# A packed copy for the counting products, units one block later, and fewer filler products in a time-warping kernel

## The diff under test

Four parts. (1) ScalarE no longer writes the sign of each ring row beside the ring for products that read ring and signs together; it copies the changed byte of each ring row, as a number, into `hist`, with the 64 steps of one column side by side, in two buffers. The products read this copy twice (a broadcast) and one more product adds a constant to the second sum; both sums are scaled and rounded alike. (2) The walk no longer waits for the counting products of the block before; at the start of a block it waits for the copy of the block before the last. The ring is written one row further on, so that a block's rows lie together. (3) A unit comes one block later, and the last two both on block 1; a stage's row sums and the first matrix of the next stage stand at the end of the stage's last block, behind that block's unit. (4) The fillers after each unit and around the first three row sums are gone. Besides, the additions of the first sequence wait only for the first sequence's units (by count).

```diff
-UNIT_AT = {STAGE_BLOCK[u // B] - u % B: u for u in range(EARLY)}
+UNITS_AT = {}
+for _u in range(EARLY):
+    UNITS_AT.setdefault(max(STAGE_BLOCK[_u // B] - 1 - _u % B, 1), []).append(_u)
...
-        both = part(reg_b, 22720, 2 * pitch, "p (q t w) -> p q t w", FP16, q=2, t=RING)
-        left = both[:, 1]
+        ring_bytes = part(reg_b, 22720, pitch, "p (t w z) -> p t w z", U8, t=RING, w=W + 2)[:, :, :, 1]
+        hist = part(reg_b, 22720 + pitch, W * TB, "p (a w t) -> p a w t", FP16, a=2, w=W)
+        beside = part(reg_b, 22720 + pitch + W * TB, TB, "p (q t) -> p q t", FP16, q=2)
...
 # ScalarE, for each block k
-                if k % 2:
-                    act.activation(left[:, at:at + n, 1:W + 1], ring[:, at - 1:at - 1 + n, 1:W + 1], ACT.Sign)\
-                       .then_inc(left_ready, 1)
-                else:
-                    act.activation(left[:, 0:1, 1:W + 1], ring[:, RING - 1:RING, 1:W + 1], ACT.Sign)
-                    act.activation(left[:, 1:n, 1:W + 1], ring[:, 0:n - 1, 1:W + 1], ACT.Sign).then_inc(left_ready, 1)
+                act.activation(hist[:, k % 2, :, 0:n].rearrange("p w t -> p t w"), ring_bytes[:, at:at + n, 1:W + 1],
+                               ACT.Copy).then_inc(hist_ready, 1)
...
-                if k in UNIT_AT:
-                    u = UNIT_AT[k]
-                    if u % B == 0:
-                        act.wait_ge(path_in_psum, 1 + u // B)
...
-                        for step in range(3 * UC):
-                            path_part(u, step // 3, step % 3)
+                for u in UNITS_AT.get(k, ()):
                     if u % B < B - 1 and u:
                         act.wait_ge(early_in_psum, JT * u)
                     for m in range(JT):
                         take_early(u, m)
                         if u % B < B - 1 and m < 3 * UC:
                             path_part(u + 1, m // 3, m % 3)
+                if k in STAGE_BLOCK[:-1]:
+                    stage = STAGE_BLOCK.index(k)
+                    act.wait_ge(path_in_psum, 1 + stage)
...
+                    for step in range(3 * UC):
+                        path_part(B * stage, step // 3, step % 3)
 # TensorE, for each block k
-                for j in range(W):
-                    last = pe.matmul(ps[k % 2][:, 0:2 * n].rearrange("p (q t) -> p q t", q=2), identb[:, :],
-                                     both[:, :, at:at + n, 1 + j], start=(j == 0), stop=(j == W - 1))
+                sums = ps[k % 2][:, 0:2 * n].rearrange("p (q t) -> p q t", q=2)
+                pe.matmul(sums, identb[:, :], beside[:, :, 0:n], start=True, stop=False)
+                for j in range(W):
+                    last = pe.matmul(sums, identb[:, :], hist[:, k % 2, j, 0:n].unsqueeze(1).broadcast_to([P, 2, n]),
+                                     start=False, stop=(j == W - 1))
                 last.then_inc(cnt_in_psum, 1)
-                pe.wait_ge(cnt_in_psum, i + 1)
-                pe.sem_inc(ring_free, 1)
-                if k in STAGE_BLOCK:
-                    busy(18, 5)
-                    row_counts(STAGE_BLOCK.index(k))
-                    busy(14, 5)
-                if k in UNIT_AT:
-                    early_expand(UNIT_AT[k])
-                    busy(22, 5)
+                for u in UNITS_AT.get(k, ()):
+                    early_expand(u)
+                if k in STAGE_BLOCK[:-1]:
+                    row_counts(STAGE_BLOCK.index(k))
+            busy(18, 5)
+            row_counts(len(STAGES) - 1)
+            busy(14, 5)
...
 # VectorE, for each step t of block k
-                if t % TB == 3 and k < NBLK - 1:
-                    dve.wait_ge(ring_free, NBLK - 1 - k)
+                if t % TB == TB - 1 and k < NBLK - 2:
+                    dve.wait_ge(hist_ready, NBLK - 2 - k)
```

More of the change, by code:

```diff
@@ L9 @@
 FP8E4 = mybir.dt.float8e4
+U8 = mybir.dt.uint8
 FP32R = mybir.dt.float32r
@@ L31 @@
 GAIN = 2.0**113
-INSIDE = 2.0**15
+INSIDE, BESIDE = 120, 36
 SPREAD, DIAG, UP = 2.0**-96, 2.0**-116, 2.0**-100
@@ L142, in dtw_ffn_kernel @@
         padm = sb("padm", [P, NT - N], BF16)
-        cmid = sb("cmid", [P, TB])
+        cmid = sb("cmid", [P, 2, TB])
         cnt = sb("cnt", [P, 2, 2, TB])
@@ L246, in dtw_ffn_kernel @@
         bwd_block = sem("bwd_block")
-        left_ready = sem("left_ready")
-        ring_free = sem("ring_free")
+        hist_ready = sem("hist_ready")
         cnt_in_psum = sem("cnt_in_psum")
@@ L415, in _ @@
                     load_choice(k - 2)
-                sp.wait_ge(cnt_rounded, 2 * (i + 1))
+                sp.wait_ge(cnt_rounded, i + 1)
                 sp.dma_start(cnt_h[:, :, TB * k:TB * k + LEN[k]], cnt[:, k % 2, :, 0:LEN[k]])\
@@ L425, in _ @@
                     for b in range(B):
-                        src = bass.AP(cnt_scr.tensor, SEG * b * NT + SKEW * (SEG - 1) + P * STAGES[stage],
-                                      [[NT - SKEW, SEG], [P * NT, 2], [1, P * UC]])
+                        src = bass.AP(cnt_scr.tensor, SEG * b * NT + SKEW * (SEG - 1) + P * STAGES[stage] + 1,
+                                      [[NT - SKEW, SEG], [P * NT - 1, 2], [1, P * UC]])
                         sp.dma_start(cun[SEG * b:SEG * b + SEG], src).then_inc(cun_loaded, 16)
@@ L488, in _ @@
             after(pool.memset(part(reg_b, 22720, 2 * pitch), 0.0))
-            r = (NT - 1) % RING
+            after(pool.memset(beside[:, 1], BESIDE))
+            r = NT % RING
             after(pool.memset(ring[:, r, 1:W + 2], GAIN))
@@ L732, in _ @@
                 act.wait_ge(cnt_in_psum, i + 1)
                 if i:
-                    act.wait_ge(cnt_rounded, 2 * i)
-                act.activation(cmid[:, 0:n], ps[k % 2][:, 0:n], ACT.Identity, bias=magic[:, 0:1], scale=1.0 / INSIDE)\
-                   .then_inc(cnt_taken, 1)
+                    act.wait_ge(cnt_rounded, i)
+                act.activation(cmid[:, :, 0:n], ps[k % 2][:, 0:2 * n].rearrange("p (q t) -> p q t", q=2), ACT.Identity,
+                               bias=magic[:, 0:1], scale=1.0 / INSIDE).then_inc(cnt_taken, 1)
@@ L737, in _ @@
                 if i >= 2:
                     act.wait_ge(cnt_written[k % 2], 16 * (i // 2))
-                act.activation(cnt[:, k % 2, 1, 0:n], ps[k % 2][:, n:2 * n], ACT.Copy).then_inc(cnt_rounded, 1)
                 act.wait_ge(cnt_taken, i + 1)
-                act.activation(cnt[:, k % 2, 0, 0:n], cmid[:, 0:n], ACT.Identity, bias=magic[:, 1:2])\
-                   .then_inc(cnt_rounded, 1)
-                if k in UNIT_AT:
-                    u = UNIT_AT[k]
-                    if u % B == 0:
-                        act.wait_ge(path_in_psum, 1 + u // B)
[L748 to L751, removed]
-                        for step in range(3 * UC):
-                            path_part(u, step // 3, step % 3)
+                act.activation(cnt[:, k % 2, :, 0:n], cmid[:, :, 0:n], ACT.Identity, bias=magic[:, 1:2])\
+                    .then_inc(cnt_rounded, 1)
@@ L759, in _ @@
                             path_part(u + 1, m // 3, m % 3)
+                if k in STAGE_BLOCK[:-1]:
+                    stage = STAGE_BLOCK.index(k)
+                    act.wait_ge(path_in_psum, 1 + stage)
+                    after(act.activation(path[:, :, :, :], ps[4][:, 0:2 * UC * B]
+                                         .rearrange("p (q i b) -> p q i b", q=2, i=UC), ACT.Copy))
+                    if stage:
+                        act.wait_ge(early_in_psum, JT * (B * stage - 1))
+                    for step in range(3 * UC):
+                        path_part(B * stage, step // 3, step % 3)
             def deviation(g):
@@ L958, in _ @@
                 i, at, n = NBLK - 1 - k, TB * (k % 2), LEN[k]
-                pe.wait_ge(left_ready, i + 1)
+                pe.wait_ge(hist_ready, i + 1)
                 if i >= 2:
-                    pe.wait_ge(cnt_rounded, 2 * (i - 1))
+                    pe.wait_ge(cnt_rounded, i - 1)
+                sums = ps[k % 2][:, 0:2 * n].rearrange("p (q t) -> p q t", q=2)
+                pe.matmul(sums, identb[:, :], beside[:, :, 0:n], start=True, stop=False)
                 for j in range(W):
-                    last = pe.matmul(ps[k % 2][:, 0:2 * n].rearrange("p (q t) -> p q t", q=2), identb[:, :],
-                                     both[:, :, at:at + n, 1 + j], start=(j == 0), stop=(j == W - 1))
+                    last = pe.matmul(sums, identb[:, :], hist[:, k % 2, j, 0:n].unsqueeze(1).broadcast_to([P, 2, n]),
+                                     start=False, stop=(j == W - 1))
                 last.then_inc(cnt_in_psum, 1)
-                pe.wait_ge(cnt_in_psum, i + 1)
-                pe.sem_inc(ring_free, 1)
-                if k in STAGE_BLOCK:
-                    busy(18, 5)
+                for u in UNITS_AT.get(k, ()):
+                    early_expand(u)
+                if k in STAGE_BLOCK[:-1]:
                     row_counts(STAGE_BLOCK.index(k))
-                    busy(14, 5)
-                if k in UNIT_AT:
```

(24 more changed lines are left out.)

## The program it belongs to

```python
def _align_one(small, large):
    D = _pairwise_euclidean(small, large)
    R = _dtw_cost(D)               # R[i,j] = D[i,j] + min(R[i-1,j], R[i,j-1], R[i-1,j-1])
    i_idx, j_idx, valid = _backtrack(R, T_small, T_large)
    contrib = small[i_idx] * valid[:, None]
    return zeros((T_large, d)).at[j_idx].add(contrib)

x = x + vmap(_align_one)(ctx_1024, _layernorm(x))
h = _layernorm(x)
x_prev = shift_by_one_row(h)
xr, xk = mu_r * h + (1 - mu_r) * x_prev, mu_k * h + (1 - mu_k) * x_prev
out = x + sigmoid(xr @ W_r.T) * (square(relu(xk @ W_k.T)) @ W_v.T)
```

## The kernel as it stood

| what | value |
|---|---|
| median of three runs | 1491.64 us (1489.8 to 1492.48) |
| profiled execution | 1489.5 us |
| its span | 1487.8 us |
| mean granted TensorE clock | 0.806 of full speed |
| PE busy | 1085.4 us (73%) |
| DVE busy | 1273.2 us (86%) |
| ACT busy | 598.6 us (40%) |
| counting products (L963), 576 of them | 129.8 us |
| one ScalarE step of a unit's matrix (L707, L709, L711) | 1.14 us |
| products of the early units (L951), 384 of them | 112.3 us |
| filler products (L829), 421 in the whole kernel | 105.3 us |

### Profiler output for the unedited kernel

The page is one execution under the profiler, slowest core; times in us unless marked ns, Lnnn a source line. Parts: engine busy times, 40 slices in busy tenths (PEclk is TensorE's granted clock), DMA queues, the critical chain, the costliest instruction groups (busy, mean ns, idle before and its releaser), DMA issues.

```text
span 1487.8 us, 21239 instructions
## 1 busy us (share of the span) xinstructions
PE 1085.4 (73%) x4573; PEld 705.7 (47%) x4590; DVE 1273.2 (86%) x9613; ACT 598.6 (40%) x926; POOL 181.9 (12%) x191
## 2 busy tenths in 40 slices
PE   6879999846634434430223799899899899999998
PEld 4663343312211113330112456455465688888887
DVE  6689999999999999999999979779582688687673
ACT  4334544334233332210011455544562355555553
POOL 4000000000000000000000011001001234443342
PEclk9888999987867666565555778878878999999999
DMA  8337654546569887463201177477467001010001
GB/s 304 41 44 131 149 131 93 114 72 122 77 159 219 233 226 158 72 179 114 77 20 32 39 178 165 98 175 177 91 149 163 1 29 58 29 58 29 22 22 43
DMA packets 199105, 159.67 MB, mean 107 GB/s; under 512 B 149152, under 2 KB 154272, under 8 KB 195904
## 3 DMA queue, kind: packets, MB, share of 16 engines
q1 hardware_dynamic: 171728, 73.61, 24.0%
q0 software_dynamic: 8048, 42.49, 12.4%
q10 hardware_dynamic: 19200, 42.21, 8.5%
HBM read 80.84 MB, written 52.28 MB: 89 GB/s over the span
## 4 chain that ended last, share of the span: by engine, by line
DVE 51%; PE 33%; ACT 10%; issue 4%; DMA 1%; SPq 0%; POOL 0%; ACTq 0%; POOLq 0%; DVEq 0%
DVE rrow L1130 18%; PE ps L1006 16%; DVE rrow L1126 10%; PE ps L963 6%; DVE reg_b L1134 4%; DVE reg_b L1138 4%; DVE reg_b L1167 4%; DVE mrow L1123 4%; PE ps L951 4%; DVE reg_b L1171 3%; PE ps L988 2%; ACT slot L711 2%; ACT work L707 2%; ACT work L709 2%; PE ps L829 1%
## 5 line engine op out<-in xcount | busy, mean ns | idle before, releaser
L1167 DVE TENSOR_TENSOR_SCAN reg_b<-reg_b 128x33 fp8e4<-128x33 bf16 x1120 | 324.8, 290 | 55.8 <-PEq L967 53.7
L1130 DVE TENSOR_TENSOR_SCAN rrow<-mrow,rrow,reg_b 128x33 f32<-128x33 f32 x1120 | 320.2, 286 | 0.0
L872 PE MATMUL ps<-reg_a,reg_b 128*128 128x512 f32 x448 | 214.2, 622 | 17.1 <-ACT reg_b L613 16.3
L963 PE MATMUL ps<-reg_b,identb 128*128 128x128 f16 (+1 forms) x576 | 129.8, 399 | 130.9 <-ACT reg_b L727 82.8
L1123 DVE TENSOR_TENSOR mrow<-rrow 128x32 f32<-128x32 f32 x1120 | 216.1, 193 | 0.6
L1171 DVE STREAM_SHUFFLE reg_b<-reg_b 128x1 bf16<-128x1 bf16 x1120 | 169.6, 151 | 0.1
L1126 DVE STREAM_SHUFFLE rrow<-rrow 128x1 f32<-128x1 f32 x1120 | 169.4, 151 | 0.2 <-issue 0.2
L963 PEld LDWEIGHTS ps<-reg_b,identb 128*128 128x128 f16 x576 | 67.8, 120 | 192.0 <-issue 51.1
L872 PEld LDWEIGHTS ps<-reg_a,reg_b 128*128 128x128 f32 x448 | 83.8, 197 | 113.8 <-issue 97.9
L626 ACT ACTIVATE reg_b<-reg_b,magic 128x2048 bf16<-128x2048 f16 (+1 forms) x18 | 35.2, 1958 | 216.1 <-DVEq L1122 201.3
L951 PE MATMUL ps<-slot 128*128 128x512 f32 x384 | 112.3, 460 | 12.3 <-ACT slot L711 9.6
(11 more groups left out here) (158 smaller groups left out, 2155.7 us busy)
## 6 DMA issues: line engine op xcount, KB each, us to landing
reg_b<-in_ctx SPq DMA_DIRECT2D x16, 1024.0 KB, 8.8
d_scratch<-reg_b ACTq DMA_DIRECT2D x64, 256.0 KB, 4.7
part_scratch<-halves ACTq DMA_DIRECT2D x32, 512.0 KB, 5.8
slot<-part_scratch POOLq DMA_DIRECT2D x16, 1024.0 KB, 10.0
reg_b<-d_scratch SPq DMA_DIRECT2D x56, 256.0 KB, 7.6
reg_a<-etmp POOLq DMA_DIRECT2D x12, 1024.0 KB, 7.1
reg_a<-reg_b POOLq DMA_DIRECT2D x12, 1024.0 KB, 8.0
choice_scratch<-reg_b ACTq DMA_DIRECT2D x16, 528.0 KB, 5.5
```

What stands on the lines that cost most here:

```text
L872: pe.matmul(ps[q % 4][:, :], ctxT[n % 2][:, k, P * b:P * b + P], xnT[:, k, N * b + C * h:N * b + C * h + C], start=(k == 0), stop=False)
L963: last = pe.matmul(ps[k % 2][:, 0:2 * n].rearrange("p (q t) -> p q t", q=2), identb[:, :], both[:, :, at:at + n, 1 + j], start=(j == 0), s ...
L1130: dve.tensor_tensor_scan(rrow[:, r, 1:W + 2], mrow[:, r, :], dring[:, k % 2, t % TB, :], rrow[:, r, 0:1], ALU.min, ALU.add).then_inc(dve_s ...
L1167: dve.tensor_tensor_scan(ring_out[:, (t - 1) % RING, 1:W + 2], choice[:, t % RING, :], ring[:, t % RING, 1:W + 2], ring[:, t % RING, 0:1], ...
```

## Expected

The ScalarE and TensorE block chain was taken to bound the backward walk; nearly all 53.7 us of waits would go, last row sums coming about 50 us earlier, less 4 us for the clock: 1444 us, range 1432 to 1470.

## On the chip

Slower: a run takes 0.96% more time than it did.

The changed kernel takes 1505.40 us (median of four runs, 1502.44 to 1508.01), against 1490.76 us for the kernel before beside it: a ratio of 1.0096, with a 95% interval of 1.0073 to 1.0120. It is slower by about 14.6 us. The profiled execution has a span of 1502.3 us, against 1487.8 us before.

The account below looks back on a forecast made before the run.

Parts of the forecast that it names:

- Which chain sets the pace: Backward walk: ScalarE and TensorE's block chain, 22.8 us against the walk's 21, causes 53.7 us of waits; nearly all should go.
- The counting products at 3 to 4 us: TensorE's counting per block: 33 packed products take 3 to 4 us instead of 7.4, blamed on the strided read.
- A block with a unit at about 19 us: ScalarE and TensorE's chain, copy to copy: about 19 us instead of 22.8, below the walk's 21 us a block.
- The way to a slower time: Transposed copy several times its 1.8 us, units at half clock, 25 us a block, doubled last block: about 1505 us; slower 0.04.
- The end of the walk: Two units on block 1 hold ScalarE some 10 us past the walk; last row sums, 1153.3 us before, about 50 us earlier.
- The clock: TensorE without fillers: clock sinks to half in places and stretches some units; 4 us taken off the gain.
- The fillers that go were not on the path: TensorE's removed fillers: not on the path, so removal saves nothing directly; only the lower clock costs, 4 us.

## Afterwards

### Why the prediction was wrong

The kernel was forecast at 1444 us and took 1505.4 us. The main cause: the packed copy on ScalarE takes 9.3 us a block where the copy it replaced took 1.9, because it writes its 2048 elements with a jump at every one. With only the order of its loops exchanged, so that it writes side by side, the copy took 3.8 us and the whole kernel 1457.63 us, 47.8 us less; the kernel before took 1492.65 us beside it.

- **Which chain sets the pace: right.** The forecast took the walk's 53.7 us of waits to come from the chain of ScalarE and TensorE that handles a block. With the copy shortened by the exchange of its loops, those waits fell to 4.2 us.

- **The counting products at 3 to 4 us: right.** They take 3.4 us for 32, instead of 7.4.

- **A block with a unit at about 19 us: wrong, and this is the step that failed.** The sum kept the old copy's 1.8 us for an instruction that had a new write pattern. At 9.3 us of copy a block takes 25 to 26 us, above both the old 22.8 and the walk's 21. The walk therefore still waited 48.3 us, now for the copy. The other terms of the sum held: with the copy at 3.7 us a block took 19.6 to 20.5 us, which with 1.8 us would be some 18 to 19 (an estimate). Nothing in the trace before showed ScalarE writing with such jumps, so the old 1.8 us was no evidence for the new copy. But the same trace had a warning: TensorE's products, which read with a jump of 68 bytes, took 7.4 us, and the forecast itself ascribed that to the jump.

- **The way to a slower time, about 1505 us with a chance of 0.04: the right suspect, the right figure partly by luck.** It named a copy of several times 1.8 us and units at half clock, together making a block of 25 us. The block did take 25.3 us, but the copy alone made it so: the part with the unit, said to stretch, did not: it took 12.9 us at a granted clock of 0.89, against 13.3 us at 0.81 before.

- **The end of the walk: wrong, about two thirds of it through the long copy's waits.** The forecast put the last row sums some 50 us earlier than their 1153.3 us, so at about 1103 us; they came at 1167.8 us, some 64 us later than that. Of these, 44 us lie in the walk, which without its 53.7 us of waits would have ended at about 1074 us instead of 1127.7, and ended at 1118.0. The other 20 us lie between the walk's end and the row sums. The forecast let ScalarE finish the last two units about 10 us after the walk; it took 31. The walk finished block 1 one block, 20.9 us, before its own end, so at about 1097 us; its copy began 15.6 us later, at 1112.7 us, behind the work of the slow blocks. The copy, the counting and two units brought ScalarE to 1149.2 us, and block 0's copy took another 9.3 us. Within the two units ScalarE waited 5.3 us for the addition of one unit in memory before it could reuse the buffer, a wait that the forecast did not have.

- **This end was also too short by itself.** With the copy's loops exchanged the walk ended at 1076.7 us, nearly as forecast, but ScalarE finished the two units 25 us behind it, not 10, and the row sums came at 1119.5 us, 43 us behind it, where the forecast had some 29. These 13 to 14 us are about what that kernel's 1457.63 us lies above the 1444 us forecast. ScalarE had lost its place at the ends of stages: the block across the third one took it 32.1 us, and blocks of 19.6 and 20.0 us behind it could hardly catch up with a walk of 20.9. With the long copy and the last unit moved alone to the last block, the walk's end to the row sums took 45.6 us instead of 51.3, and the kernel 1500.11 us.

- **The clock: right that it falls, but it is not the cause of the loss.** The granted clock, full speed being the 2.4 GHz level and 0.5 the 1.2 GHz one, fell from 0.82 to 0.67 between 840 and 945 us, where TensorE has idle time ahead of each block's products in place of fillers. But the units did not run at the low clock: it was 0.50 while TensorE stood idle beside the copy (849.3 to 858.6 us) and in the counting products, and 0.89 in the part of a block that holds the unit (862.3 to 875.3 us), against 0.81 in that part before (892.7 to 906.0 us). That part took 12.9 us (862.32 to 875.26) against 13.3 us before. With the copy's loops exchanged the clock was 0.70 in that stretch and the kernel gained 35 us over the kernel before. The 4 us that the forecast took off for the clock were not measured: with the fillers put back it rose to 0.77 and the kernel took 1524.93 us, 19.5 us more, but the fillers themselves stood in the way.

- **"The fillers that go were not on the path": wrong, and the trace before shows it.** The chain that ended last in the kernel before, at the end of its second and its last stage (start us, us, what):

```profile
924.32 4.70 PE ps L829 x21
929.02 7.27 PE ps L963 x32
...
1135.56 4.70 PE ps L829 x21
1140.26 7.27 PE ps L963 x32
```

  4.7 us of fillers stood directly ahead of the counting of each of these stages' last blocks; the forecast had only the unit's 9.1 us between the walk's end and the last count. Put back into the changed kernel, 8.65 us of them stood between a unit and the row sums that ScalarE waited for. Their removal was a gain hidden under the copy's loss. So was the move of the units: with the units back on their old blocks, and the long copy kept, the kernel took 1526.02 us.

That it is the jump and not the byte type was shown by writing the copy in rows: from the same bytes it took 1.91 us and the kernel 1467.52 us, with products that jumped and took 6.9 us. Nor did the walk beside it slow the copy: block 0's copy ran while VectorE stood still behind the walk, and took 9.3 us too. That it is no collision at 128 bytes was shown by a distance of 132 bytes, with which the copy took 9.2 us and the kernel 1503.67 us. The Trainium skill says in "SBUF — State Buffer" (Door 1, the note on cachelines) that accesses that stay in a 16-byte line run at full rate and that each one that crosses to a new line pays. This case's traces agree: 1.91 us with neighbours on both sides, 3.83 us with a jump in the reads, 9.32 us with a jump in the writes. The copy that jumped in its writes thus took more than twice as long as the one that jumped in its reads; why the two sides differ is not shown.

What stays open: a copy that is packed and takes 1.9 us was not found, so whether the forecast's 1444 us can be had is not known. With the 3.8 us copy the walk still stood 44.6 us between its end and the last bounds, and why the sums of a stage then lay 4.6 and 6.6 us in transfers was not tried.

### What to carry to other kernels

When a change moves a transposition from one engine to another, price the instruction that now jumps from a row with the same pattern, on the same side of it; the old instruction's time, with the same element count, is no evidence for it. Try the jump on the reading side too (here 3.8 us against 9.3 on ScalarE), and weigh it over both engines together: here a saving of 4.0 us on TensorE cost 7.4 us on ScalarE in the same chain. Before calling filler work free, look for it on the chain that ended last. A change of several parts can hide gains under one bad part: here the units' new place and the fillers' removal were each worth some 20 us beside the long copy.

### What the runs showed of the hardware

- A ScalarE copy of 128x2048 bytes to 16-bit numbers took 1.91 us when it wrote side by side and read every second byte (0.93 ns an element), 3.83 us when it read every 68 bytes (1.87 ns), and 9.32 us or 9.22 us when it wrote every 128 or 132 bytes (4.55 and 4.50 ns).
- TensorE's products of 128 columns started 0.107 us apart when they read side by side (3.41 us for 32), 0.216 us when they read every 64 bytes (6.92 us), both at a granted clock of 0.50, and 0.232 us when they read every 68 bytes (7.43 us, in the kernel before, at a granted clock of 0.67 between 885.0 and 892.3 us). At the same clock the jump doubled their time.
- The mean clock of a stretch did not tell the clock of the work in it: between 840 and 945 us of the changed kernel it was 0.67, but 0.50 while TensorE stood idle beside a copy (849.3 to 858.6 us) and in the counting products behind it, and 0.89 in the unit that followed (862.3 to 875.3 us).
